# Graph attention on one core: a second turned unit, rows in natural order, and work moved between GpSimd and VectorE

**Profile.** One profiled execution on the slowest core, in us unless ns is written; L12 is line 12 of the kernel. 1 busy time (PEld: TensorE's weight loads), 2 busy tenths in 40 slices (PEclk: granted clock), 3 DMA queues, 4 the chain that ended last, 5 costly groups with the idle time before them and its releaser, 6 DMA issues.

```text
span 478.2 us, 11572 instructions
## 1 busy us (share of the span) xinstructions
PE 454.0 (95%) x3777; PEld 343.9 (72%) x3777; DVE 440.5 (92%) x859; ACT 418.4 (87%) x559; POOL 429.4 (90%) x295
## 2 busy tenths in 40 slices
PE   6879999999999999999999999999999999999974
PEld 5347777777777777777777777777777777777763
DVE  5989999999999999999999999999999999999983
ACT  5888899998898889889888988988898898889891
POOL 1759799999999999999999999999999999999931
PEclk9999999999999999999999999999999999999999
DMA  7964516545434764744455454445545445770120
GB/s 246 413 241 158 195 53 205 204 183 199 155 127 154 205 204 181 199 147 134 158 204 204 182 198 145 135 158 204 204 183 199 143 134 160 205 193 17 23 57 16
DMA packets 46136, 80.43 MB, mean 168 GB/s; under 512 B 35584, under 2 KB 41728, under 8 KB 41728
## 3 DMA queue, kind: packets, MB, share of 16 engines
q1 hardware_dynamic: 45408, 79.70, 49.8%
q10 hardware_dynamic: 672, 0.00, 0.1%
HBM read 69.21 MB, written 2.10 MB: 149 GB/s over the span
## 4 chain that ended last, share of the span: by engine, by line
PE 43%; DVE 25%; issue 20%; POOL 5%; DMA 3%; ACT 2%; SPq 1%; DVEq 1%; POOLq 0%
PE work_ps L535 11%; PE work_ps L555 10%; DVE probT_lo L878 10%; DVE probs L929 8%; PE score_ps L489 6%; PE work_ps L557 5%; PE score_ps L498 5%; PE score_ps L490 5%; DVE probs L942 4%; DMA adj<-in_adj 3%; POOL probs L394 3%; POOL mask L388 2%; ACT probT_hi L769 2%; DVE chunk_max L929 1%; DVE stats L991 1%
## 5 line engine op out<-in xcount | busy, mean ns | idle before, releaser
L394 POOL TENSOR_TENSOR probs<-probs,relu 128x1024 f32<-128x1024 f32 x93 | 220.3, 2369 | 9.1 <-ACT relu L706 8.9
L388 POOL TENSOR_SCALAR mask<-adj 128x1024 bf16<-128x1024 int32 x128 | 172.2, 1356 | 12.6 <-DMA adj<-in_adj 12.6
L555 PE MATMUL work_ps<-xparts,probT_hi 128*128 128x257 f16 x896 | 174.5, 274 | 3.0 <-DVE probT_lo L878 2.3
L769 ACT ACTIVATE probT_hi<-work_ps 128x512 f16<-128x512 f32 x224 | 132.8, 593 | 42.1 <-PE work_ps L535 41.4
L878 DVE SCALAR_TENSOR_TENSOR probT_lo<-work_ps,probT_hi 128x512 f16<-128x512 f32 x224 | 153.0, 683 | 11.5 <-ACT probT_hi L769 11.1
L557 PE MATMUL work_ps<-xparts,probT_lo 128*128 128x129 f16 x896 | 162.5, 218 | 0.0
L706 ACT ACTIVATE relu<-probs,relu_bias 128x1024 f32<-128x1024 f32 x124 | 142.1, 1146 | 0.3 <-DVE chunk_max L929 0.3
L535 PEld LDWEIGHTS work_ps<-ident,probs 128*128 128x128 f32 x896 | 110.9, 140 | 41.2
L535 PE MATMUL work_ps<-ident,probs 128*128 128x128 f32 x896 | 134.1, 273 | 0.0
L739 ACT ACTIVATE probs<-probs,shift 128x1024 f32<-128x1024 f32 (+1 forms) x128 | 132.8, 1038 | 0.0
L929 DVE CUSTOM_DVE_ANT_0 probs<-score_ps,mask,chunk_max 128x1024 f32<-128x1024 f32 x93 | 118.0, 1269 | 0.0
(11 more groups left out here) (75 smaller groups left out, 312.9 us busy)
## 6 DMA issues: line engine op xcount, KB each, us to landing
adj<-in_adj SPq DMA_DIRECT2D x30, 2048.0 KB, 7.3
adj<-in_adj SPq DMA_DIRECT2D x4, 1024.0 KB, 12.6
x<-in_x SPq DMA_DIRECT2D x4, 512.0 KB, 8.6
out<-normed SPq DMA_DIRECT2D x32, 64.0 KB, 1.6
turned<-turn SPq DMA_TRANSPOSE x32, 2.7
w_col<-in_L_gnn_W ACTq DMA_DIRECT2D x1, 2.0 KB, 4.6
b_all<-in_L_gnn_b ACTq DMA_DIRECT2D x1, 2.0 KB, 6.7
```

What stands on the lines that cost most here:

```text
L388: nc.gpsimd.tensor_scalar(in_blocks(mask[:, s, cols]), in_rows(adj[:, s, cols]), -1.0, BIG, ALU.add, ALU.mult).then_inc(mask_ready, 1)
L394: nc.gpsimd.tensor_tensor(part, part, relu[:, c % 2, :], ALU.add).then_inc(leaky_ready, 1)
L555: nc.tensor.matmul(mixed_ps[:, 0:2 * D + 1], hi, xparts[:, m, 0:2 * D + 1], start=begin, stop=False, skip_group_check=True)
L769: nc.scalar.activation(out, trans_ps[:, bank(i, g), :], ACT.Copy, scale=PROB_SCALE).then_inc(high_ready, 1)
```

**Timings so far.**

- median of 3 runs: 480.27 us
- profiled execution, its own time: 480.12 us
- its span: 478.2 us
- PE / PEld busy: 454.0 (95%) / 343.9 (72%)
- DVE busy: 440.5 (92%)
- ACT busy: 418.4 (87%)
- POOL busy: 429.4 (90%)
- DMA queue q1: 45408 packets, 79.70 MB, 49.8% of 16 engines

**Reference program.**

```python
hw = hidden[None, :, :] * W[:, None, :]
e = jnp.einsum('knd,md->knm', hw, hidden) + b[:, None, None]
e = leaky_relu(e, 0.2)
alpha = where(adj == 1, e[0], -9e15)      # heads 1 to 3: where adj == 2, 3, 4
alpha = softmax(alpha, axis=-1)
x = layernorm(x + alpha @ hidden, axis=-1)
```

**Patch.** Two units of a tile are turned by DMA instead of one, so that TensorE transposes 6 instead of 7. The rows of x, adj and out are taken in natural order, and the mask is written without a rearranged view. Of the last chunk's leaky sum GpSimd does the first 512 columns and VectorE the last 512. GpSimd still makes rstd, but VectorE normalises, in a slot of its own 22 slots after the mix; the store comes a tile later.

```diff
-TURNED = 1
+TURNED = 2
 UNITS_T = UNITS - TURNED
 EXPS = UNITS_T // 2 + TURNED % 2
...
-    x_rows = x_d.rearrange("(a p b) d -> p a b d", p=P, b=2)
-    adj_rows = adj_d.rearrange("(a p b) m -> b p a m", p=P, b=2)
-    out_rows = out_d.rearrange("(a p b) d -> b p a d", p=P, b=2)
+    x_rows = x_d.rearrange("(a b p) d -> p a b d", p=P, b=2)
+    adj_rows = adj_d.rearrange("(a b p) m -> b p a m", p=P, b=2)
+    out_rows = out_d.rearrange("(a b p) d -> b p a d", p=P, b=2)
...
             k = UNITS_T * i + g - TURNED - 4
             if k >= 0:
-                eng.wait_ge(mixed, UNITS * (k // UNITS_T) + k % UNITS_T + 1)
+                t = k % UNITS_T
+                eng.wait_ge(mixed, UNITS * (k // UNITS_T) + t + (2 if t == UNITS_T - 1 else 1))
...
-            STORE_LAG = 5
+            STORE_LAG = 6
...
-                        store(k, j - 3 + s, 1 - s)
+                        store(k, j - 3, s)
...
-                nc.gpsimd.tensor_scalar(in_blocks(mask[:, s, cols]), in_rows(adj[:, s, cols]), -1.0, BIG,
+                nc.gpsimd.tensor_scalar(mask[:, s, cols], adj[:, s, cols], -1.0, BIG,
                                         ALU.add, ALU.mult).then_inc(mask_ready, 1)
 
             def leaky(i, s, c):
-                part = probs[:, s, HALF * c:HALF * c + HALF]
+                width = HALF if c < QUARTERS - 1 else BANK
+                part = probs[:, s, HALF * c:HALF * c + width]
                 pool.wait_ge(relu_ready, QUARTERS * i + c + 1)
-                nc.gpsimd.tensor_tensor(part, part, relu[:, c % 2, :], ALU.add).then_inc(leaky_ready, 1)
-
-            def normalise(i, s):
+                nc.gpsimd.tensor_tensor(part, part, relu[:, c % 2, 0:width], ALU.add).then_inc(leaky_ready, 1)
+
+            def deviation(i, s):
                 pool.wait_ge(eps_added, i + 1)
                 nc.gpsimd.tensor_tensor(rstd[:, s:s + 1], var_eps[:, s:s + 1], minus_half[:, :],
                                         ALU.pow).then_inc(rstd_ready, 1)
-                pool.wait_ge(rstd_ready, i + 1)
-                if not first(i, 2):
-                    pool.wait_ge(stored[s], 8 * (i - s))
-                settled(pool)
-                nc.gpsimd.tensor_scalar(normed[:, s, :], y[:, s, :], mean_var[:, s, 0:1], rstd[:, s:s + 1],
-                                        ALU.subtract, ALU.mult).then_inc(norm_ready, 1)
...
-                        if exists(i) and not first(i, HEAD) and c < QUARTERS - 1:
+                        if exists(i) and not first(i, HEAD):
                             leaky(i, s, c)
                         if c == 1 and exists(i - 3):
-                            normalise(i - 3, 1 - s)
+                            deviation(i - 3, 1 - s)
...
-                    if g == UNITS - 1:
-                        mix_turned(i, off % 2, 0)
-                for n in range(1, TURNED):
-                    off, u = back_t(j, r, MIX_LAG + UNITS + n - 1)
-                    if u == 0 and exists(2 * j + off):
-                        mix_turned(2 * j + off, off % 2, n)
+                    n = g - (UNITS - 3 if is_last(i) else UNITS - 2)
+                    if 0 <= n < TURNED:
+                        mix_turned(i, off % 2, n)
...
-                part = probs[:, off % 2, N - HALF:N]
-                nc.vector.tensor_tensor(part, part, relu[:, 1, :], ALU.add).then_inc(last_leaky_ready, 1)
+                part = probs[:, off % 2, N - BANK:N]
+                nc.vector.tensor_tensor(part, part, relu[:, 1, BANK:HALF], ALU.add).then_inc(last_leaky_ready, 1)
...
-                off, u = back_0(j, r, MIX_LAG + (8, 8, 8, 9, 10, 10)[step])
+                off, u = back_0(j, r, MIX_LAG + (8, 8, 8, 10, 10, 11)[step])
...
+            def do_norm(j, r):
+
+                for i, slot in ((TILES - 2, -2), (2 * j + back(r, NORM_LAG)[0], 0)):
+                    off, u = back(r, NORM_LAG + slot)
+                    if u or 2 * j + off != i or not exists(i) or (slot == 0 and i == TILES - 2):
+                        continue
+                    s = i % 2
+                    dve.wait_ge(rstd_ready, i + 1)
+                    if not first(i, 2):
+                        dve.wait_ge(stored[s], 8 * (i - s))
+                    nc.vector.tensor_scalar(normed[:, s, :], y[:, s, :], mean_var[:, s, 0:1], rstd[:, s:s + 1],
+                                            ALU.subtract, ALU.mult).then_inc(norm_ready, 1)
...
                     do_tail(j, r, 3)
-                    do_tail(j, r, 4)
+                    do_norm(j, r)
                     do_masked(j, r)
                     do_tail(j, r, 5)
                     do_max(j, r, 1)
+                    do_tail(j, r, 4)
                     do_last_leaky(j, r)
```

More of the change, by code:

```diff
@@ L72, in ps @@
             return ctx.enter_context(nc.psum_tensor(name, shape, dt))
[L74 to L80, removed]
         def sem(name):
@@ L253, in wait_probT, with is_last @@
             if k >= 0:
-                eng.wait_ge(mixed, UNITS * (k // UNITS_T) + k % UNITS_T + 1)
+                t = k % UNITS_T
+                eng.wait_ge(mixed, UNITS * (k // UNITS_T) + t + (2 if t == UNITS_T - 1 else 1))
+        def is_last(tile):
+            return isinstance(tile, int) and tile == TILES - 1
         def exists(tile):
@@ L302, in graph_attention @@
         MIX_LAG = T_LAG + 2
+        NORM_LAG = MIX_LAG + 22
         X_RANGE_AT = (5, 9, 13)
@@ L426, in _ @@
                 pair(j)
-            normalise(TILES - 1, 1)
+            deviation(TILES - 1, 1)
             pool.wait_ge(flag_ready, 1)
@@ L568, in mix_unit @@
                     last = mix_block(g * BLOCKS + k, probT_hi[:, n, P * k:P * k + P], probT_lo[:, n, P * k:P * k + P],
-                                     g == TURNED and k == 0, False)
+                                     g == TURNED and k == 0,
+                                     is_last(i) and g == UNITS - 1 and k == BLOCKS - 1)
                 last.then_inc(mixed, 1)
@@ L577, in mix_turned @@
                     last = mix_block(m, turned[:, s, m, :], turned[:, s, TURNED * BLOCKS + m, :],
-                                     False, m == TURNED * BLOCKS - 1)
+                                     False, not is_last(i) and m == TURNED * BLOCKS - 1)
                 last.then_inc(mixed, 1)
@@ L698, in do_relu @@
                 act.wait_ge(masked_ready, q + 1)
[L699 to L705, removed]
+                if c >= 2 or not first(i, HEAD + 1):
+                    act.wait_ge(leaky_ready, QUARTERS * (i - HEAD) + c - 1)
+                if c == 1 and not first(i, HEAD + 1):
+                    act.wait_ge(last_leaky_ready, i - HEAD)
                 nc.scalar.activation(relu[:, c % 2, :], probs[:, off % 2, HALF * c:HALF * c + HALF], ACT.Relu,
@@ L726, in wait_leaky @@
                     act.wait_ge(masked_ready, QUARTERS * i + c + 1)
-                elif c < QUARTERS - 1:
-                    act.wait_ge(leaky_ready, (QUARTERS - 1) * (i - HEAD) + c + 1)
-                else:
-                    act.wait_ge(last_leaky_ready, i - HEAD + 1)
+                else:
+                    act.wait_ge(leaky_ready, QUARTERS * (i - HEAD) + c + 1)
+                    if c == QUARTERS - 1:
+                        act.wait_ge(last_leaky_ready, i - HEAD + 1)
             def exp_chunk(i, s, c):
                 cols = slice(max(HALF * c, TURNED * BANK), HALF * c + HALF)
-                if cols.start == cols.stop:
+                if cols.start >= cols.stop:
                     return
@@ L1105, in _ @@
                         tmp = [adj[:, 1, n * BANK:n * BANK + BANK].bitcast(f32) for n in range(3)]
-                        own(nc.vector.tensor_copy(in_blocks(a), in_rows(adj[:, 0, cols])))
+                        own(nc.vector.tensor_copy(a, adj[:, 0, cols]))
                         own(nc.vector.tensor_scalar(tmp[0], a, 1.0, NEG, ALU.is_lt, ALU.mult))
```

**Predicted.** GpSimd was taken to bound the kernel: 13.96 + 0.08 - 0.45, about 13.6 us a tile; 0.37 us in about 30 tiles is 11 us, less 1 us at the start, so 480.3 - 10 gives 470 us, range 462 to 481.

**Effect.** Run time went down by 3.7%.

The changed kernel takes 462.51 us (461.94 to 462.75 in 4 runs) beside 480.24 us for the kernel before on the same chip: a ratio of 0.9631, with a 95% interval of 0.9615 to 0.9648. It is faster by 17.7 us, where 10 were forecast.

A forecast was written before the change was run, and what follows sets the result against it.

The forecast's parts named there:

- GpSimd sets the pace: Middle of the run: GpSimd's instructions stand back to back but for a 0.30 us gap, so it sets the 13.96 us tile.
- The moved work is a wash: GpSimd, per tile: normalise and its gap go, 1.10 us; half a leaky sum comes, about 1.18 us; net +0.08 us.
- The hold on the masks halves: Two GpSimd masks beside VectorE's leaky sum lose 0.90 us; with that sum halved, 0.45 us of it goes per tile.
- a loss at the start: Start of the run: loading x in shorter rows takes 1 us off the gain.
- The number of tiles: Whole run: the 0.37 us gain per tile counts in about 30 tiles, 11 us.
- TensorE is not in the way: TensorE loses one unit of transposes, 0.43 us per tile, and so does not limit a tile of 13.6 us.
- The normalise on VectorE costs a few tenths: VectorE, per tile: trades about 1.04 us of leaky sum for a normalise of 128 columns, a few tenths of a us.
- The way to the other side: GpSimd's half sum meets VectorE's and is slowed, the 0.90 us stays: tile 14.04 us, run near 483 us; slower 0.20.

**Why the prediction was right in direction and mechanism, and its gain too small.**

The main cause: GpSimd paced the kernel before at 13.96 us a tile, and the change shortened that tile to 13.24 us: masks without the view took off 0.36 us, and the moved work together with VectorE's halved sum another 0.36. The second turned unit lowered TensorE's floor from 13.64 to 13.20 us, without which the tile would have stopped at 13.6. The row order alone, put on the kernel before, brought it from 480.2 to 472.1 us; the other parts together brought the rest, to 462.5. The measured 462.5 us lies only half a microsecond inside the forecast range of 462 to 481.

- **GpSimd sets the pace: right for the kernel before.** Its instructions stood back to back before and after. In the changed kernel, with the normalise back on GpSimd and its half sum taken away, the tile took 13.60 us and the kernel 471.9 us. In the changed kernel itself TensorE has no idle time either, so there GpSimd no longer sets the pace alone.
- **The moved work is a wash: right.** The normalise and its gap took away 1.10 us a tile, the half sum brought 1.23, where 1.18 was forecast.
- **The hold on the masks halves: right.** The forecast was 0.45 us less of 0.90. VectorE's half sum lengthens one mask from 1.05 to 1.48 us, a hold of 0.43. With the whole sum back the two masks took 3.04 us, a hold of 0.94. Moved work and hold together are worth 13.60 - 13.24 = 0.36 us; forecast: 0.37.
- **The step that failed: the sum left out the mask's view.** Natural row order was entered only as a loss at the start, 1 us. But the masks are on GpSimd, four in a tile, and a straight one takes 1.05 us where the view, which reads every second column, took 1.14. That is 0.09 x 4 = 0.36 us a tile, as much as all that the forecast had counted. With the view alone put back into the changed kernel, such masks took 1.14 us again and an undisturbed tile 13.59. With the order alone changed in the kernel before, a tile fell to 13.62 us and the kernel to 472.1 us, 8.1 us less; 470 us was too high by 7.5.
- **The number of tiles was too large, and the error partly hid the other.** 30 tiles were counted; an added 0.36 us a tile cost 9.4 us, which is 26 tiles, and the trace shows 27 steps at the pace. The first four tiles don't run at it: in the trace the changed kernel is still 0.85 us behind at the fourth and gains 19.3 us from there on. The start was 1.5 us later (forecast: 1) and the drain 0.8 us longer. As an estimate from these numbers, the view left out makes 27 x 0.36 = 9.7 us too little gain, and three tiles too many (1.1), the start (0.5) and the drain (0.8) take back 2.4: 7.3 of the 7.5 us.
- **TensorE is not in the way: right, but only by the second unit, and only just.** With its floor of 13.20 us TensorE had 0.4 us to spare at the forecast's tile of 13.6 us, and none is seen at 13.24. With one unit turned, TensorE had no idle time, the tile took 13.62 us and the kernel 471.1 us. And on top of the order alone (472.1 us) the second unit was worth 0.2 us as long as GpSimd kept the normalise (471.9 us). On the same kernel the moved work was worth 1.0 us as long as one unit was turned (471.1 us). Together the two were worth 9.6 us, since GpSimd and TensorE both stood near 13.6.
- **The normalise on VectorE costs a few tenths: wrong, without effect.** It takes 0.99 us while GpSimd is at work and 0.34 us near the end, when GpSimd is idle. VectorE is busy 13.90 of 14 us, but no engine was seen to wait for it in the middle of the run.
- **The way to the other side didn't come about.** GpSimd's new half sum wasn't lengthened (1.26 to 1.28 us, and 1.27 near the end, with no sum of VectorE beside it); VectorE's half waited for it instead, and then held one mask for half as long as before.

**What to carry to other kernels.**

When one engine runs back to back, every instruction on it counts, and so does every edit that only changes the shape of its operands: price the access pattern of the repeated instruction before the work that moves. A relief of one engine alone stops at the floor of the next, and where two engines stand level it shows next to nothing until both are relieved (0.2 and 1.0 us here, but 9.6 together); compute the next engine's floor before a part is dropped as worthless. Count only the tiles that run at the pace, by comparing the start of the same instruction early and late in the trace.

**What the runs showed of the hardware that was not expected.**

- A mask of 128 x 1024 int32 on GpSimd took 1.05 us straight and 1.14 us through the view (every second column, 8 bytes apart). The Trainium skill ("GPSIMD Engine Reference", section "Performance pitfalls for Q7 kernels") names a cost of strided reads for steps over 8 bytes, about half as much again; at 8 bytes this trace shows 9%, and whether the stride or the view's extra dimensions make it was not separated.
- How long GpSimd is held by VectorE's sum goes by the time that the sum takes alone: 0.94 us for 128 x 1024 (1.22 us alone) and 0.43 for 128 x 512 (0.67 alone). It was 0.94 too where VectorE itself didn't have to wait.
- VectorE can be kept waiting through several instructions of GpSimd in a row. In the changed kernel with paired rows, and so with the mask through the view behind GpSimd's half sum, VectorE's 0.67 us sum took 5.9 to 6.0 us in three tiles of 31, through three further instructions of GpSimd. TensorE then idled 4.26 us and came back at a granted clock of 0.50, the 1.2 GHz level, and from this sum to the next tile's 20.35 us passed instead of 13.6. Runs of that kernel spread from 482.9 to 488.7 us. With the sum 0.6 us later two of 31 still took 5.4 us; the changed kernel shows none. The cause stays open.
